# Relations 0 to 4 of a graph layer as seven block products in place of eight

### Which function is being tuned?

```python
def _rgcn(x, edge_index, edge_type, weight, root, bias):
    src, dst = (edge_index[0], edge_index[1])
    msgs = x[src]
    out = x @ root + bias
    for r in range(weight.shape[0]):          # 8 relations, weight[r] is 1024 x 1024
        mask = (edge_type == r).astype(x.dtype)
        sums = jax.ops.segment_sum(msgs * mask[:, None], dst, num_segments=n)
        cnt = jax.ops.segment_sum(mask, dst, num_segments=n)
        mean = sums / jnp.maximum(cnt, 1.0)[:, None]
        out = out + mean @ weight[r]
    return out

xn = _layernorm(x)
x = x + gnn(xn, ...) + mix(xn, ...)           # gnn: u = _rgcn(xn, ...), then the gate
x = x + ffn(_layernorm(x))
```

### What does the change do?

The products of relations 0 to 4 are made by the scheme of Strassen and Winograd on blocks of two by two: tiles 0 to 4 and 5 to 9 of the rows, the lower and upper 512 features, the left and right 512 columns. Seven runs of five units per relation replace eight blocks of five; a unit is half a step (four slices, twelve products). Four of the seven runs take sums of row blocks: GpSimd and VectorE make them once at the start, they are stored in DRAM (`x_sums`), and before each unit of such a run its tile is loaded over the lower half of the late tiles, whose own data is kept in `x_late`. VectorE makes the sums of weight blocks and adds each unit's PSUM result into running sums or into the slot that is stored. Every second low row of the weights is made by VectorE, and the others by GpSimd. The schedule has 198 steps in place of 210; the steps of the edge lists and of the attention are 4 to 6 later, the gathers 12 earlier.

```diff
+SREL = GROUPS[0][1]
+ORDER = (1, 2, 6, 7, 4, 5, 3)
+RUNS = [(r, i) for r in range(SREL) for i in ORDER]
+NRUN = len(RUNS)
+UNITS = NRUN * PAIRS
...
+PH2 = NT + (UNITS + 1) // 2
+SKIP = E0 - PH2
+NSTEP = NE - SKIP
...
-RUNS_AT = ((12, 7), (13, 7), (15, 3), (16, 3))
-SCATTER_FROM, SCATTER_EACH = 19, 3
-KEYS_FROM = 20
-QUERIES_FROM, QUERIES_EACH = 41, 3
-LISTS_AT = 75
-COUNT_FROM = 79
+RUN_ENDS_AT = ((16, 3), (17, 3), (18, 7), (19, 7))
+SCATTER_FROM, SCATTER_EACH = 24, 3
+KEYS_FROM = 26
+QUERIES_FROM, QUERIES_EACH = 47, 3
...
+LISTS_AT = 79
+COUNT_FROM = 83
 COUNTED_AT = COUNT_FROM - (-NOV // KT) + 2
-AGG_FROM = (113, 178, NSTEP - 2)
-QUANT_FROM, QUANT_STEPS = 118, 7
+AGG_FROM = (PH2 + 3, PH2 + 68, NSTEP - 2)
+QUANT_FROM, QUANT_STEPS = PH2 + 8, 7
+FETCH_EACH = 4
...
+def low_on_dve(j, k):
+
+    return j > 0 and k % 2 == 1
...
+T_AHEAD = 3
+SUMS_OUT_AT = (0, 1, 3, 5, 8)
+SUMS_HI_AT = (8, 9, 11, 12, 13)
...
+        sx_d = nc.dram_tensor("x_sums", [PAIRS, 2, P, 4, HW], I32).ap()
+        ax_d = nc.dram_tensor("x_late", [PAIRS, 2, P, HW], I32).ap()
...
+            def load_slot(x):
+
+                p = x % PAIRS
+                t = PAIRS + p
+                if x >= PAIRS:
+                    sp.wait_ge(prod, NT + STREAM_UNITS[x - PAIRS] + 1)
+                else:
+                    sp.wait_ge(prod, t + 1)
+                    sp.wait_ge(ax_out, 32 * PAIRS + after_raw)
+                    sp.wait_ge(sx_out[p % 2], 32 * (p // 2 + 1) + after_first)
+                for half, to in enumerate((XTH, XTL)):
+                    place = to[:, t, 0:HK, :].rearrange("p k n -> p (k n)").bitcast(I32)
+                    from_ = ax_d[p, half] if x >= len(STREAM_UNITS) else \
+                        sx_d[p, half][:, STREAMED[unit_of(STREAM_UNITS[x])[1]], :]
+                    sp.dma_start(place, from_).then_inc(slot_in[p], 16)
...
+            def store_sums_x(p):
+
+                sp.wait_ge(sx_hi, p + 1 + after_xth)
+                sp.dma_start(sx_d[p, 0], sx_high(p).bitcast(I32)).then_inc(sx_out[p % 2], 16)
+                sp.wait_ge(sx_summed, 4 * p + 4 + after_ln)
+                sp.dma_start(sx_d[p, 1], sx_tile(p).bitcast(I32)).then_inc(sx_out[p % 2], 16)
...
+            def unit_loads(w):
+
+                if w - 1 in STREAM_UNITS:
+                    load_slot(STREAM_UNITS.index(w - 1) + PAIRS)
+                if PAIRS <= w < 2 * PAIRS:
+                    load_slot(w - PAIRS)
+                if w in SUMS_OUT_AT:
+                    store_sums_x(SUMS_OUT_AT.index(w))
+                j, k = divmod(w + T_AHEAD, PAIRS)
+                if 2 <= j + 1 < NRUN and k < HK:
+                    load_t(j + 1, k)
...
+            def x_part(p, place):
...
+                if place == 0 and p >= 2:
+                    pool.wait_ge(sx_out[p % 2], 32 * (p // 2) + after_first)
...
+                return g.tensor_tensor(sx_tile(p)[:, place, :], flat(XTH), flat(XTL), ALU.add)
...
+            def sums_x(p):
+
+                x_ = sx_tile(p)
+                part = lambda j: x_[:, j, :]
+                dve.wait_ge(sx_parts, p + 1 + after_rstd)
+                v.tensor_tensor(part(2), part(1), part(2), ALU.add)
+                v.tensor_tensor(part(1), part(0), part(1), ALU.subtract).then_inc(sx_summed, 1)
+                dve.wait_ge(sx_summed, 4 * p + 1 + after_ln)
+                v.tensor_tensor(part(0), part(2), part(0), ALU.subtract).then_inc(sx_summed, 1)
+                dve.wait_ge(sx_summed, 4 * p + 2 + after_ln)
+                v.tensor_tensor(part(3), part(3), part(0), ALU.subtract).then_inc(sx_summed, 1)
...
+            def combine(j, k):
...
+                if i == 6:
+                    x = RING_ROWS.index((j, k))
+                    dve.wait_ge(raw_in[x % RINGS], ring_count(x))
+                    dve.wait_ge(piece_in[k], 16 * (4 * r + 2))
+                    v.tensor_tensor(TD[k], TD[k], ring_slot(x), ALU.subtract).then_inc(combined, 1)
+                    dve.wait_ge(combined, COMBINED[j, k, 0] + after_xtl)
+                    low_done(dve, t_row(run_of(r, 1), k))
+                    v.tensor_tensor(TA[k], TA[k], TD[k], ALU.add).then_inc(combined, 1)
...
+            def collect(w):
+
+                r, i, p = unit_of(w)
+                got, e = ps[:, unit_bank(NT + w), :], block_of(w)
+                if i == 1:
+                    return
+                dve.wait_ge(prod, NT + w + 1)
+                if i == 6:
+                    dve.wait_ge(v_copied, PAIRS * r + p + 1 + after_xn)
+                    v.tensor_tensor(VS[p], got, VS[p], ALU.add).then_inc(v_added, 1)
+                    return
...
+            sums_x(2)
+            sums_lo(2)
+            sums_x(3)
+            sums_lo(3)
+            next_unit(PAIRS + 1)
+            sums_x(PAIRS - 1)
+            next_unit()
+            sums_lo(PAIRS - 1)
+            next_unit(2)
+            dve.wait_ge(sx_out[0], 96 + after_first)
             edge_words()
             edge_places()
             bucket_totals()
...
+            def unit(w, beside, n, k0):
+
+                j = w // PAIRS
+                r, i, p = unit_of(w)
+                t, back = x_place(i, p)
+                bank = unit_bank(NT + w)
+                if i in STREAMED:
+                    pe.wait_ge(slot_in[p], 32 * (STREAM_UNITS.index(w) // PAIRS + 1) + after_x[p])
+                unit_free(pe, NT + w - 4)
+                for k in range(HK):
+                    if p == 0:
+                        low_done(pe, t_row(j, k))
+                    for m, (a, b) in enumerate(((XTH, t_hi(j, k)), (XTH, t_lo(j, k)), (XTL, t_hi(j, k)))):
+                        mm = t_.matmul(ps[:, bank, :], a[:, t, back + k, :], b,
+                                       start=(k == 0 and m == 0), stop=(k == HK - 1 and m == 2))
...
-            for n in range(NSTEP):
+            for n in range(NT):
+                product(n, beside)
+            for w in range(UNITS):
+                unit(w, beside, NT + w // 2, HK * (w % 2))
+            for n in range(PH2, NSTEP):
                 product(n, beside)
```

More of the change, by code:

```diff
@@ L155, with pair_unit, unit_of, t_row @@
 RAWS = 3
+RINGS = RAWS + 1
+def pair_unit(n, k):
+    return 2 * (n - NT) + k // HK
+def unit_of(w):
+    return (*RUNS[w // PAIRS], w % PAIRS)
+def t_row(j, k):
+    return KT + HK * j + k
+def std_row(q):
+    return KT + HK * NRUN + q - KT * HALF0
+def run_of(r, i):
+    return RUNS.index((r, i))
+BLOCKS_TO = [NT + sum(i in BLOCK_OF for _, i in RUNS[:j]) * PAIRS for j in range(NRUN + 1)]
+def block_of(w):
+    return BLOCKS_TO[w // PAIRS] + w % PAIRS if unit_of(w)[1] in BLOCK_OF else None
+def sums_to(w):
+    return sum(unit_of(x)[1] in (5, 6, 7) for x in range(w + 1))
+STREAM_UNITS = [w for w in range(UNITS) if unit_of(w)[1] in STREAMED]
+RING_ROWS = [(j, k) for j, (r, i) in enumerate(RUNS) for k in range(HK) if i in (2, 3, 4, 6)]
+def low_on_dve(j, k):
+    return j > 0 and k % 2 == 1
+def low_table():
+    table, counts = [], [0, 0]
+    for x in range(KT + HK * NRUN + KT * (NH + 2 - HALF0)):
+        j, k = divmod(x - KT, HK)
+        on_dve = x < KT or (j < NRUN and low_on_dve(j, k)) or             (std_row(KT * HALF0) <= x < std_row(KT * (HALF0 + 1)) and k % 2 == 1)
+        counts[on_dve] += 1
+        table.append((on_dve, counts[on_dve]))
+    return table
+LOWS = low_table()
+def combined_table():
+    table = {}
+    for j, (r, i) in enumerate(RUNS):
+        for k in range(HK):
+            for part in range({6: 2, 4: 1, 5: 1}.get(i, 0)):
+                table[j, k, part] = len(table) + 1
+    return table
+COMBINED = combined_table()
+def block_at(n):
+    return n if n < NT else n + SKIP
+def prods_to(e):
+    return e + 1 if e < NT else NT + UNITS + e - E0 + 1
+PRODS = prods_to(NE - 1)
+EARLY_ROWS = {UNITS - 6: (0,), UNITS - 5: (1,), UNITS - 4: (2, 3), UNITS - 3: (4, 5), UNITS - 2: (6,),
+              UNITS - 1: (7,)}
+T_AHEAD = 3
+SUMS_OUT_AT = (0, 1, 3, 5, 8)
+SUMS_HI_AT = (8, 9, 11, 12, 13)
 def gather_step(m):
@@ new lines, in t_lo, with t_source, low_done, x_place @@
+        def t_lo(j, k):
+            return WL[:, 0, k, :] if j % 2 == 0 else WL[:, 1, HK + k, :]
+        def t_source(j, k):
+            i = RUNS[j][1]
+            if i in (1, 5, 6):
+                return TA[k]
+            if i == 7:
+                return TD[k]
+            return ring_slot(RING_ROWS.index((j, k)))
+        def low_done(eng, x):
+            on_dve, count = LOWS[x]
+            eng.wait_ge(w_low if on_dve else w_lo, count)
+        def x_place(i, p):
+            return {1: (p, 0), 2: (p, HK), 4: (PAIRS + p, HK)}.get(i, (PAIRS + p, 0))
@@ new lines, in sx_tile, with sx_high, std_count @@
+        def sx_tile(p):
+            if p % 2 == 0:
+                return SX4[:]
+            if p == 1:
+                return TDW[:]
+            return XS[:, 4:6, :].rearrange("p a (b c) -> p (a b) c", b=2)
+        def sx_high(p):
+            return SXH[:] if p % 2 == 0 else \
```

(139 more changed lines are left out.)

356 lines of the change are left out of this document (280 added, 76 removed).

### Where does the old version spend its time?

The page is one execution under the profiler, slowest core; times in us unless marked ns, Lnnn a source line. Parts: engine busy times, 40 slices in busy tenths (PEclk is TensorE's granted clock), DMA queues, the critical chain, the costliest instruction groups (busy, mean ns, idle before and its releaser), DMA issues.

```text
span 1564.1 us, 19074 instructions
## 1 busy us (share of the span) xinstructions
PE 1531.9 (98%) x7138; PEld 1252.8 (80%) x7138; DVE 876.9 (56%) x1330; ACT 411.6 (26%) x598; POOL 812.7 (52%) x700
## 2 busy tenths in 40 slices
PE   7999999999999999999999999999999999999998
PEld 6987777777778688887888888888887877888997
DVE  5354222444442320005778888786667774798986
ACT  5421112222222112112222222222222113234231
POOL 5327766667664136557546545455567644233230
PEclk9999999999999999999999999999999999999999
DMA  6332333333333222228777787777899994452111
GB/s 224 103 104 79 84 83 92 112 102 111 103 96 119 72 76 100 83 74 261 275 235 256 262 281 246 258 250 244 285 345 321 313 314 167 182 190 76 41 41 51
DMA packets 120571, 262.48 MB, mean 168 GB/s; under 512 B 23465, under 2 KB 37024, under 8 KB 120472
## 3 DMA queue, kind: packets, MB, share of 16 engines
q1 hardware_dynamic: 48680, 109.34, 20.8%
q0 software_dynamic: 33056, 83.02, 17.6%
q10 hardware_dynamic: 38736, 68.83, 11.9%
HBM read 193.33 MB, written 80.06 MB: 175 GB/s over the span
## 4 chain that ended last, share of the span: by engine, by line
PE 67%; issue 9%; DVE 9%; POOL 6%; DMA 6%; ACT 1%; SPq 0%; ACTq 0%; POOLq 0%; DVEq 0%
PE ps L1900 51%; DMA u_sum<-u_rows 3%; POOL weight_list L939 3%; PE ps L2141 3%; PE ps L2192 2%; POOL WL L890 2%; PE ps L2027 2%; PE ps L2150 1%; PE ps L1983 1%; PE ps L2019 1%; PE ps L2232 1%; POOL source_rows L946 1%; DVE u_sum L1616 1%; DVE source_rows_lo L1600 1%; PE ps L2007 1%
## 5 line engine op out<-in xcount | busy, mean ns | idle before, releaser
L1900 PE MATMUL ps<-WH,XTH 128*128 128x512 f32 (+1 forms) x1680 | 665.8, 396 | 0.5 <-DVE XTL L1111 0.5
L1900 PE MATMUL ps<-WH,XTL 128*128 128x512 f32 (+1 forms) x1680 | 652.0, 388 | 0.0
L1900 PE MATMUL ps<-WL,XTH 128*128 128x512 f32 (+1 forms) x1680 | 651.4, 388 | 0.0
L890 POOL TENSOR_TENSOR WL<-RAW,WH 128x512 fp32r<-128x512 f32 x176 | 235.7, 1340 | 277.6 <-ACT WH L2331 275.5
L1900 PEld LDWEIGHTS ps<-WH,XTH 128*128 128x128 f32 x1680 | 317.2, 189 | 67.3 <-issue 7.1
L1900 PEld LDWEIGHTS ps<-WH,XTL 128*128 128x128 f32 x1680 | 316.1, 188 | 64.3
L1900 PEld LDWEIGHTS ps<-WL,XTH 128*128 128x128 f32 x1680 | 316.8, 189 | 60.5 <-issue 2.4
L946 POOL DMA_INDIRECT source_rows<-relation_rows,row_list x180 | 222.3, 1235 | 212.8 <-DVE u_sum L1616 114.9
L2359 ACT ACTIVATE product_rows<-ps 128x512 f32<-128x512 f32 x180 | 107.5, 597 | 664.8 <-PE ps L1900 602.5
L967 POOL DMA_INDIRECT edge_lists<-edge_words x160 | 196.9, 1231 | 46.4 <-issue 45.1
L1600 DVE SCALAR_TENSOR_TENSOR source_rows_lo<-source_rows,weight_list,source_rows_hi 128x1024 fp32r<-128x1024 f32 x50 | 76.4, 1529 | 202.7 <-issue 139.9
(11 more groups left out here) (330 smaller groups left out, 1484.9 us busy)
## 6 DMA issues: line engine op xcount, KB each, us to landing
relation_rows<-product_rows ACTq DMA_DIRECT2D x160, 256.0 KB
RAW<-in_L_gnn_weight SPq DMA_DIRECT2D x128, 256.0 KB
u_rows<-u_sum SPq DMA_DIRECT2D x20, 512.0 KB
RAW<-in_L_gnn_w_gate SPq DMA_DIRECT2D x32, 256.0 KB
mix_rows<-mix_rows_out ACTq DMA_DIRECT2D x10, 512.0 KB
root_rows<-product_rows ACTq DMA_DIRECT2D x20, 256.0 KB
u_sum<-u_rows SPq DMA_DIRECT2D x10, 512.0 KB, 6.4
bias_rows<-root_rows SPq DMA_DIRECT2D x10, 512.0 KB
```

The source lines that it names most:

```text
L890: g.tensor_tensor(WL[:, h % 2, k, 0:w], RAW[:, q % RAWS, 0:w], WH[:, h % 2, k, 0:w].bitcast(F32), ALU.subtract).then_inc(w_lo, 1)
L1900: mm = t_.matmul(ps[:, bank, 0:w], a[:, t, k, :], b[:, s, k, 0:w], start=(k == 0 and j == 0), stop=(k == KT - 1 and j == 2))
```

### What were the times without the change?

| | before |
|---|---|
| time, median of 3 runs (lowest, highest) | 1566.87 us (1566.75, 1568.32) |
| span of the profiled execution, first to last instruction | 1564.1 us |
| mean granted TensorE clock, as a share of full speed | 0.997 |
| TensorE busy | 1531.9 us (98%) |
| VectorE busy | 876.9 us (56%) |
| GpSimd busy | 812.7 us (52%) |
| ScalarE busy | 411.6 us (26%) |
| HBM read, written | 193.33 MB, 80.06 MB |

### What did the forecast say?

TensorE was taken to set the pace where the change acts: 1566.9 us less 68 us for fewer products, plus 20 us (8 us of TensorE waits, 12 us at the start), gave 1519 us, range 1502 to 1552.

### Did it help?

The kernel now needs 2.5% more time.

The kernel became slower: 1607.34 us (median of four runs, 1605.17 to 1607.72) against 1566.81 us measured beside it, a ratio of 1.0253 with a 95% interval of 1.0239 to 1.0268.

What follows compares the result with a forecast made beforehand.

Steps and rivals of the forecast that it cites:

- 20 us given back: Whole kernel: the losses set against the 68 us saved, 12 us at the start and 8 us of TensorE waits.
- The saving of 68 us: Relations 0 to 4: 420 products each in place of 480, 300 fewer in all, at 0.226 us, 68 us off TensorE's path.
- The start at 12 us: Start: five row sums on GpSimd and VectorE, 10.5 MB to DRAM and back, edge chain behind them; 12 us lost.
- VectorE in the queries at 8 us: Query stretch: VectorE near 90% busy, in order, with waits both ways; 8 us of TensorE waits.
- the forecast's 21 us in 50: Query stretch: VectorE's added work, about 1.14 us a unit, 21 us in 50 on top of 23 us.
- The stages behind move up by 12 steps with their own spacing kept, so nothing there gives it back: Stages behind relations 0 to 4: they start 12 steps earlier with unchanged spacing, so no loss there.
- The way to slower that it named: VectorE falls behind at 35 weight changes, 2 us each (70 us), plus 15 us at the start: 1584 us; slower had chance 0.11.

### Why was the prediction wrong?

The prediction forecast 1519 us, with 68 us saved and 20 us given back; the kernel took 1607.34 us. The saving was right, and what is given back was undersized by a factor of five: 107 us.

The main cause is the start. Up to the first query step 51 us are lost, and nearly all of it goes with making five sums of row blocks, storing them and sharing out their buffers: with the row sums left out, and all else of the change kept, 6 us of the 51 us remain, and the kernel took 1559.42 us, 48 us less, and was 0.6% faster than before the change.

- **The saving of 68 us** (300 products at 0.226 us) held: 12.5 steps of the schedule went, 5.46 us each. With the row sums, VectorE's adds and half of the weight fetches left out together the kernel took 1516.71 us. That this lies beside the 1519 us of the forecast is chance: that run leaves out work that the change needs, and the forecast had priced this work at 20 us.
- **The start at 12 us** is the step that failed most. The prediction had the right parts (GpSimd parts, VectorE sums, 10.5 MB out and back, the edge chain behind them), but it priced the work, and not its order. Three sums pass through one buffer, each waiting for the stores of the one before (landed at 83, 102 and 137 us); VectorE's program puts the last two tiles' low parts behind the first sum (8.2 and 3.2 us of waits before relation 0 begins) and the first low rows of a weight behind the fourth (12.0 us); and the edge chain's first run ends come 9.1 us late. The first stall inside the relations came at unit 5, not at units 10 to 14. Storing the bytes is the smaller part: with a quarter of them stored the kernel took 1593.73 us, 14 us less. One price was wrong too: VectorE's four adds of 128x512 took 8.3 us for the first sum, with GpSimd at work beside them, and 2.7 us for the second, with GpSimd idle. No run parted this from the order.
- **VectorE in the queries at 8 us** named the right stage, the right engine and waits both ways, and was too small: the query steps lost 34 us. VectorE's added work there was sized about right (75 us measured, 83 us by the forecast's 21 us in 50), though 150 adds of units were counted and the kernel makes 175. The waits were not sized right: TensorE waits 14.6 us for ScalarE's copy of the attention, which stands in ScalarE's program behind high rows of weights, which wait for VectorE's combinations. With VectorE's adds taken away these steps fell from 231.8 to 214.4 us, the waits for the copy to 2.9 us, and the kernel took 1580.2 us. The rest of their excess stayed, in part as one wait of 6.6 us for the first query, and its cause is open.
- **"The stages behind move up by 12 steps with their own spacing kept, so nothing there gives it back"** failed by 18 us. The gathers' start moved 12 steps up, while the counts that the weight fetches need come 4 steps later, so the fetches were pressed from two to four a step. GpSimd then makes no low row for 10.5 us at a time, and its gathers start behind the fetches too. With half of the fetches left out the kernel took 1592.88 us, and the 20 steps behind relation 4 122.0 us in place of 137.4 us.
- **No term for the clock.** Where TensorE waited, the granted clock fell (0.977 over the span in place of 0.997), and its busy time fell by 41.4 us instead of 68 us: some 27 us of the 107 us, as an estimate, are products made more slowly. It went with the waits: with the row sums left out the clock was 1.00 between 100 and 150 us, where it had been 0.74.
- **The way to slower that it named**, 2 us at each of 35 weight changes and 15 us at the start, gave a slower time too (1584 us), but not for what happened: TensorE's waits for low rows within the relations sum to 19.5 us, 12.0 us of them in a single wait. Putting all low rows back on GpSimd left the kernel at 1612.72 us, no faster.
- **The streamed tiles** cost TensorE 0.6 us of direct waits in the whole kernel, about the nothing that was assumed. What their traffic costs through other loads, such as the weight row ahead of the first query, no run shows.

### What carries over to other kernels?

Fewer products are worth what they take from TensorE only where every other queue keeps its order in time: before pricing such a change, walk each engine's program and ask what stands ahead of the next thing that TensorE needs. A preparation that passes through one buffer in turn can cost its full round trip (make, split, store, land) for each turn, whatever its busy time is; here the turns ended at 83, 102 and 137 us. When a stage is pulled forward, look at what feeds it: work that is pressed together to be ready in time loads an engine in a stretch in which it also serves the main stream.

### What did the runs show of the hardware?

VectorE's adds of two SBUF operands were much slower beside GpSimd's. The same add of 128x512 takes 0.69 us at 75 to 78 us, when GpSimd is idle, and 1.63 to 4.22 us while GpSimd makes the parts of a row sum (its own adds of 128x512). VectorE's timeline of the kernel after, and then GpSimd's:

```profile
57.80 4.22 DVE L1474 TENSOR_TENSOR x_sums_a<-x_sums_a 128x512 f32<-128x512 f32 x1
...
75.08 0.68 DVE L1471 TENSOR_TENSOR weight_differences<-weight_differences 128x512 f32<-128x512 f32 x1
```

```profile
57.77 5.37 POOL L1220 TENSOR_TENSOR weight_differences<-XTH,XTL 128x512 f32<-128x512 f32 x4
83.00 5.04 POOL L1220 TENSOR_TENSOR x_sums_a<-XTH,XTL 128x512 f32<-128x512 f32 x4 [19.86 <-DMA x_sums<-x_sums_a]
...
102.42 7.88 POOL L1220 TENSOR_TENSOR x_sums_a<-XTH,XTL 128x512 f32<-128x512 f32 x4 [6.12 <-DMA x_sums<-x_sums_a]
```

GpSimd loses too: four parts take 5.04 us alone and 7.88 us beside VectorE's work at 102 to 110 us. The Trainium skill, page "SBUF — State Buffer", section "Who interferes with whom", says that a VectorE instruction with two SBUF inputs contends with a GpSimd instruction that reads SBUF, as its second input comes through a read interface that the two share. The trace agrees: the adds above were slowed, and VectorE's adds of a unit's result, whose one operand lies in PSUM, take 0.69 us also beside GpSimd's adds. The 4.22 us of one add are 0.69 us and a wait of 3.5 us, longer than two of GpSimd's parts (5.37 us for the four).

The granted clock fell with the waits: it was 0.74 in the stretch from 100 to 150 us, where TensorE was busy for 29.62 of 50 us and waited for the row sums, and 1.00 in the same stretch with the row sums left out. Below 1.00 a part of the stretch ran at 1.2 in place of 2.4 GHz.
